# Whole loads for the first block of a graph diffusion layer, x in three pieces, chunks of 1024 columns

## The edit

Loads 0 to 7 are no longer transferred chunk by chunk: load 0 comes in two halves of 512 KB (4 KB to a partition), loads 1 to 7 whole (8 KB to a partition), the last load in four pieces as before. x is laid out with 16 KB to a partition and comes in three pieces: 256 KB ahead of load 0, 768 KB between the halves of load 0, 1024 KB ahead of load 2. Load 0 is worked on in chunks of 512, 512 and 1024 columns, the other loads but the last in chunks of 1024: 131 chunks instead of 142. One unused product after each of the first 14 chunks becomes two after each of the first 7. ScalarE runs one Copy of a single column before it waits for x.

```diff
--- before.py
+++ after.py
@@ -55,17 +55,23 @@
 OWN_AT = [0] + [4] * 7 + [0]
 
 
+PIECE_TABLE = []
+for _load in range(LOADS):
+    _size = LOAD // 2 if _load == 0 else LOAD // 4 if _load == LOADS - 1 else LOAD
+    PIECE_TABLE += [(_load, _start, _size) for _start in range(0, LOAD, _size)]
+
+X_PIECES = [(0, 4), (4, 16), (16, 32)]
+X_AHEAD_OF = [(0, 0), (0, LOAD // 2), (2, 0)]
+
+
 CHUNK = 1024
-SMALL = FIRST_LOAD[1] + 2
-FINE = SMALL + 2
 CHUNK_TABLE = []
 for _load in range(LOADS):
-    _size = CHUNK // 2 if _load < SMALL or _load == LOADS - 1 else CHUNK
-    CHUNK_TABLE += [(_load, _start, _size) for _start in range(0, LOAD, _size)]
+    _sizes = [CHUNK // 2, CHUNK // 2, CHUNK] if _load == 0 else [CHUNK // 2] * 4 if _load == LOADS - 1 else [CHUNK] * 2
+    CHUNK_TABLE += [(_load, sum(_sizes[:_i]), _size) for _i, _size in enumerate(_sizes)]
 CHUNKS = len(CHUNK_TABLE)
 CHUNKS_THROUGH = [sum(entry[0] <= load for entry in CHUNK_TABLE) for load in range(LOADS)]
 FIRST_CHUNK = [sum(entry[0] < load for entry in CHUNK_TABLE) for load in FIRST_LOAD]
-PER_X = FIRST_CHUNK[1] // XG
 
 
 def block_of_load(load):
@@ -89,6 +95,16 @@
     b = block_of_load(load)
     at = load - FIRST_LOAD[b]
     return 0 if at == OWN_AT[b] else at + 1 if at < OWN_AT[b] else at
+
+
+def x_group(c):
+
+    load, start, size = CHUNK_TABLE[c]
+    return (group_of_load(load) * (LOAD // WIDTHS[0]) + start // WIDTHS[0]) // XT
+
+
+def begins_x(c):
+    return c < FIRST_CHUNK[1] and (c == 0 or x_group(c) != x_group(c - 1))
 
 
 def plan():
@@ -166,9 +182,9 @@
         turn_ps = ps("turn_ps", [P, OT, 512])
 
         raw_loaded = [sem(f"raw_loaded{k}") for k in range(RAW)]
-        first_loaded = [sem(f"first_loaded{k}") for k in range(CHUNKS_THROUGH[FINE - 1])]
-        last_loaded = [sem(f"last_loaded{k}") for k in range(CHUNKS - CHUNKS_THROUGH[LOADS - 2])]
-        x_loaded = [sem(f"x_loaded{g}") for g in range(XG)]
+        first_loaded = [sem(f"first_loaded{k}") for k in range(2)]
+        last_loaded = [sem(f"last_loaded{k}") for k in range(4)]
+        x_loaded = [sem(f"x_loaded{k}") for k in range(len(X_PIECES))]
         spectrum_loaded = sem("spectrum_loaded")
         out_stored = sem("out_stored")
         zeros_ready = sem("zeros_ready")
@@ -207,10 +223,13 @@
             load, start, size = CHUNK_TABLE[c]
             return raw[:, load % RAW, start:start + size]
 
-        def x_raw(g):
-
-            per = XG // X_SLOTS
-            return raw[:, RAW - X_SLOTS + g // per, g % per * XT * C:(g % per + 1) * XT * C]
+        def x_raw(first, end):
+
+            per = NT // X_SLOTS
+            return raw[:, RAW - X_SLOTS + first // per, first % per * C:(first % per + end - first) * C]
+
+        def x_raw_group(g):
+            return x_raw(g * XT, (g + 1) * XT)
 
         def split_chunk(parts, c):
             return parts[:, c % SPLIT, :CHUNK_TABLE[c][2]]
@@ -221,11 +240,11 @@
 
         def loaded(load, start):
 
-            if load < FINE:
-                return first_loaded[[entry[:2] for entry in CHUNK_TABLE].index((load, start))], 16
+            if load == 0:
+                return first_loaded[start * 2 // LOAD], 16
             if load == LOADS - 1:
-                return last_loaded[start * 2 // CHUNK], 16
-            before = [k for k in range(FINE, load) if k % RAW == load % RAW]
+                return last_loaded[start * 4 // LOAD], 16
+            before = [k for k in range(1, load) if k % RAW == load % RAW]
             return raw_loaded[load % RAW], 16 * (len(before) + 1)
 
         def spectrum(parts, kt):
@@ -240,30 +259,22 @@
 
         @block.sync
         def _(sp):
-            def load_chunk(c):
-                load, start, size = CHUNK_TABLE[c]
-                sp.dma_start(raw_chunk(c), adj[load][:, start:start + size]).then_inc(loaded(load, start)[0], 16)
-
-            for c in range(FIRST_CHUNK[1]):
-                if c % PER_X == 0:
-                    g = c // PER_X
-                    sp.dma_start(x_raw(g), x[g]).then_inc(x_loaded[g], 16)
-                load_chunk(c)
-            for load in range(FIRST_LOAD[1], LOADS):
+            for load, start, size in PIECE_TABLE:
+                if (load, start) in X_AHEAD_OF:
+                    k = X_AHEAD_OF.index((load, start))
+                    first, end = X_PIECES[k]
+                    sp.dma_start(x_raw(first, end), x[:, first * C:end * C]).then_inc(x_loaded[k], 16)
                 if RAW - X_SLOTS <= load < RAW:
 
                     sp.wait_ge(x_lo_ready, (load - (RAW - X_SLOTS) + 1) * XG // X_SLOTS)
-                if load >= RAW:
+                if load >= RAW and start == 0:
 
                     sp.wait_ge(a_lo_ready, CHUNKS_THROUGH[load - RAW])
                     b = block_of_load(load - RAW)
                     if load - RAW == own_load(b):
                         sp.wait_ge(turned, FIRST_KT[b + 1])
-                if load < FINE or load == LOADS - 1:
-                    for c in range(CHUNKS_THROUGH[load - 1], CHUNKS_THROUGH[load]):
-                        load_chunk(c)
-                else:
-                    sp.dma_start(raw[:, load % RAW], adj[load]).then_inc(loaded(load, 0)[0], 16)
+                sp.dma_start(raw[:, load % RAW, start:start + size], adj[load][:, start:start + size]
+                             ).then_inc(loaded(load, start)[0], 16)
 
             sp.wait_ge(rows_ready_dve, OT // 2)
             sp.dma_start(out[:, OT // 2:], out_sb[:, OT // 2:]).then_inc(out_stored, 16)
@@ -280,9 +291,13 @@
 
         @block.scalar
         def _(act):
+
+            act.wait_ge(eps_ready, 1)
+            act.activation(std[:, :1], eps_sb[:], ACT.Copy)
+
             def split_x_high(g):
-                act.wait_ge(x_loaded[g], 16)
-                act.activation(x_hi[:, g * XT:(g + 1) * XT].rearrange("p n c -> p (n c)"), x_raw(g),
+                act.wait_ge(x_loaded[[g * XT < end for first, end in X_PIECES].index(True)], 16)
+                act.activation(x_hi[:, g * XT:(g + 1) * XT].rearrange("p n c -> p (n c)"), x_raw_group(g),
                                ACT.Copy).then_inc(x_hi_ready, 1)
 
             def split_high(c):
@@ -316,8 +331,8 @@
             for c in range(-AHEAD, CHUNKS):
                 h = c + AHEAD
                 if h < CHUNKS:
-                    if h < FIRST_CHUNK[1] and h % PER_X == 0:
-                        split_x_high(h // PER_X)
+                    if begins_x(h):
+                        split_x_high(x_group(h))
                     split_high(h)
                 if c == 2:
                     act.wait_ge(ident_ready, 1)
@@ -357,7 +372,7 @@
             def split_x_low(g):
                 dve.wait_ge(x_hi_ready, g + 1)
                 part = slice(g * XT, (g + 1) * XT)
-                dve.tensor_tensor(x_lo[:, part].rearrange("p n c -> p (n c)"), x_raw(g),
+                dve.tensor_tensor(x_lo[:, part].rearrange("p n c -> p (n c)"), x_raw_group(g),
                                   x_hi[:, part].bitcast(F32).rearrange("p n c -> p (n c)"),
                                   ALU.subtract).then_inc(x_lo_ready, 1)
 
@@ -393,8 +408,8 @@
             for c in range(-AHEAD, CHUNKS):
                 h = c + AHEAD
                 if h < CHUNKS:
-                    if h < FIRST_CHUNK[1] and h % PER_X == 0:
-                        split_x_low(h // PER_X)
+                    if begins_x(h):
+                        split_x_low(x_group(h))
                     split_low(h)
                 if c == 1:
                     dve.wait_ge(spectrum_loaded, 32)
@@ -436,7 +451,7 @@
                 hi, lo = split_chunk(a_hi, c), split_chunk(a_lo, c)
                 pe.wait_ge(a_hi_ready, c + 1)
                 if b == 0:
-                    pe.wait_ge(x_lo_ready, c // PER_X + 1)
+                    pe.wait_ge(x_lo_ready, x_group(c) + 1)
                 if c == FIRST_CHUNK[b] and b >= 2:
 
                     pe.wait_ge(y_copied, b - 1)
@@ -497,7 +512,8 @@
                 first_products(c)
                 if c < FIRST_CHUNK[1] - 2:
 
-                    pe.matmul(yt_ps[:], x_hi[:, 0], x_hi[:, :XT].rearrange("p n c -> p (n c)"), start=True, stop=True)
+                    for i in range(2):
+                        pe.matmul(yt_ps[:], x_hi[:, 0], x_hi[:, :XT].rearrange("p n c -> p (n c)"), start=True, stop=True)
                 if c == FIRST_CHUNK[1] // 2:
                     add_x()
                 for kt in beside["turn"].get(c, []):
@@ -522,7 +538,7 @@
     def dram(name, shape, kind):
         return nc.dram_tensor(name, shape, F32, kind=kind).ap()
 
-    heat_layernorm(nc, dram("x", [XG, P, XT, C], "ExternalInput"), dram("adj", [LOADS, P, LOAD], "ExternalInput"),
+    heat_layernorm(nc, dram("x", [P, NT * C], "ExternalInput"), dram("adj", [LOADS, P, LOAD], "ExternalInput"),
                    dram("evals", [P, KT], "ExternalInput"), dram("t", [P, 1], "ExternalInput"),
                    dram("out", [P, OT, C], "ExternalOutput"))
     return nc
@@ -538,7 +554,7 @@
```

(2 more changed lines are left out.)

## The program it belongs to

```python
def reference(x, adj, evals, t):            # x 4096x128, adj 4096x4096, evals 4096, t 1; all float32
    t_eff = jnp.clip(t[0], 1e-08, None)
    x_spec = jnp.einsum('nk,nc->kc', adj, x)
    coefs = jnp.exp(-evals * t_eff)[:, None]
    out = jnp.einsum('nk,kc->nc', adj, coefs * x_spec)
    return _layernorm(x + out, axis=-1)      # over the 128 channels, eps 1e-5, no weights
```

## Where the time went without the edit

| | |
|---|---|
| time, median of 3 | 259.15 us |
| profiled execution: time, span of the slowest core | 258.29 us, 256.7 us |
| spans of the 8 cores | 250.4 to 256.7 us |
| TensorE (PE) busy | 233.7 us, 91% |
| VectorE (DVE) busy | 192.3 us, 75% |
| ScalarE (ACT) busy | 168.5 us, 66% |
| HBM read | 69.22 MB, 271 GB/s over the span |
| adj transfers of 1024, 512, 256 KB | 55, 4, 28 |
| x transfers of 256 KB | 8 |

### Profiler output for the unedited kernel

One profiled execution on the slowest core, in us unless ns is written; L12 is line 12 of the kernel. 1 busy time (PEld: TensorE's weight loads), 2 busy tenths in 40 slices (PEclk: granted clock), 3 DMA queues, 4 the chain that ended last, 5 costly groups with the idle time before them and its releaser, 6 DMA issues.

```text
span 256.7 us, 4013 instructions; the slowest of 8 cores (250.4 to 256.7 us)
## 1 busy us (share of the span) xinstructions
PE 233.7 (91%) x1152; PEld 190.9 (74%) x1152; DVE 192.3 (75%) x215; ACT 168.5 (66%) x210; POOL 1.9 (1%) x8
## 2 busy tenths in 40 slices
PE   4599967799959999999999999999999999999971
PEld 2487744568748888888888888888888888889950
DVE  1377856477998898988799779986898699965313
ACT  2379666466876787777777667866787578755112
POOL 2000000000000000000000000000000000000000
PEclk9799999999979999999999999999999999999998
DMA  6999999999999999999999999998999899600001
GB/s 86 281 272 239 293 267 342 325 341 347 338 347 340 345 340 343 345 338 324 346 311 350 306 315 296 342 347 267 313 317 351 286 281 315 223 0 4 0 0 45
DMA packets 14053, 69.75 MB, mean 272 GB/s; under 512 B 1600, under 2 KB 1872, under 8 KB 6992
## 3 DMA queue, kind: packets, MB, share of 16 engines
q1 hardware_dynamic: 13824, 69.34, 83.2%
q0 software_dynamic: 64, 0.02, 0.2%
q10 hardware_dynamic: 144, 0.13, 0.2%
HBM read 69.22 MB, written 0.26 MB: 271 GB/s over the span
## 4 chain that ended last, share of the span: by engine, by line
PE 70%; DMA 16%; SPq 8%; issue 2%; ACT 1%; DVE 1%; ACTq 0%; DVEq 0%
PE y_ps L444 19%; PE y_ps L448 19%; PE y_ps L445 18%; DMA raw<-adj 16%; SPq L245 5%; PE turn_ps L469 4%; SPq L250 3%; PE o_ps L486 3%; PE o_ps L490 3%; PE o_ps L487 3%; PE yt_ps L479 2%; ACT a_hi L293 1%; DVE a_lo L366 0%; ACT y_sb L347 0%; DVE stats L412 0%
## 5 line engine op out<-in xcount | busy, mean ns | idle before, releaser
L366 DVE TENSOR_TENSOR a_lo<-raw,a_hi 128x1024 fp32r<-128x1024 f32 (+1 forms) x142 | 156.2, 1118 | 45.0 <-ACT a_hi L293 41.9
L293 ACT ACTIVATE a_hi<-raw 128x1024 fp32r<-128x1024 f32 (+1 forms) x142 | 136.1, 973 | 65.0 <-PE y_ps L448 38.1
L444 PE MATMUL y_ps<-a_hi,x_hi 128*128 128x512 f32 (+1 forms) x288 | 108.3, 382 | 9.9 <-ACT a_hi L293 9.5
L445 PE MATMUL y_ps<-a_hi,x_lo 128*128 128x512 f32 (+1 forms) x288 | 105.0, 370 | 0.0
L448 PE MATMUL y_ps<-a_lo,x_hi 128*128 128x512 f32 (+1 forms) x288 | 84.1, 375 | 0.8 <-DVE a_lo L366 0.5
L444 PEld LDWEIGHTS y_ps<-a_hi,x_hi 128*128 128x128 f32 x288 | 55.2, 192 | 22.6 <-issue 14.0
L448 PEld LDWEIGHTS y_ps<-a_lo,x_hi 128*128 128x128 f32 x288 | 51.8, 191 | 13.9 <-issue 4.7
L445 PEld LDWEIGHTS y_ps<-a_hi,x_lo 128*128 128x128 f32 x288 | 55.4, 192 | 8.5
L371 DVE TENSOR_TENSOR at_lo<-turn_ps,at_hi 128x512 fp32r<-128x512 f32 x32 | 21.9, 684 | 0.0
L300 ACT ACTIVATE at_hi<-turn_ps 128x512 fp32r<-128x512 f32 x32 | 18.6, 580 | 1.3 <-PE turn_ps L469 1.3
L469 PE MATMUL turn_ps<-ident,raw 128*128 128x128 f32 x128 | 19.2, 272 | 0.0
(11 more groups left out here) (38 smaller groups left out, 51.1 us busy)
## 6 DMA issues: line engine op xcount, KB each, us to landing
raw<-adj SPq DMA_DIRECT2D x55, 1024.0 KB, 21.4
raw<-adj SPq DMA_DIRECT2D x28, 256.0 KB, 8.5
raw<-x SPq DMA_DIRECT2D x8, 256.0 KB, 7.7
raw<-adj SPq DMA_DIRECT2D x4, 512.0 KB, 13.0
out<-y_sb SPq DMA_DIRECT2D x1, 128.0 KB, 1.9
out<-y_sb ACTq DMA_DIRECT2D x1, 128.0 KB, 2.0
evals_sb<-evals POOLq DMA_DIRECT2D x1, 16.0 KB, 6.1
t_sb<-t POOLq DMA_DIRECT2D x1, 0.5 KB, 7.8
```

The costliest lines, as they stand in the source:

```text
L293: act.activation(split_chunk(a_hi, c), raw_chunk(c), ACT.Copy).then_inc(a_hi_ready, 1)
L366: dve.tensor_tensor(split_chunk(a_lo, c), raw_chunk(c), split_chunk(a_hi, c).bitcast(F32), ALU.subtract).then_inc(a_lo_ready, 1)
L444: pe.matmul(y, x_hi[:, n], hi[:, columns], start=c == FIRST_CHUNK[b] and i == 0, stop=False)
L445: pe.matmul(y, x_lo[:, n], hi[:, columns], start=False, stop=False)
```

## On the chip

Change in run time: -2.5%.

The changed kernel takes 251.19 us (median of 4 runs, 250.84 to 251.96) against 258.64 us (257.56 to 259.23) for the kernel before in the same comparison: a ratio of 0.9745, 95% interval 0.9702 to 0.9787, or 7.45 us less. The spans of the cores are 244.5 to 249.3 us, where they were 250.4 to 256.7.

A forecast was written before the change was run, and what follows sets the result against it. TensorE was taken to set the end from about 74 us on, held up before by loads; loads up to 6.6 us sooner, less 0.5 us given back, left about 6 us: 253.0 us, range 250.0 to 257.0.

The forecast's parts named there:

- TensorE sets the end from about 74 us on, and loads that land sooner pull the stretch forward: Waits up to about 74 us: sooner loads in the first 72 us pull forward TensorE's stretch, busy 169.12 of 177 us.
- Loads land up to 6.6 us sooner, since the rate rises to that of the later stretch: Loads of 8 to 40 us: 8.67 MB at 342 instead of 271 GB/s take 25.4 us, landing up to 6.6 us sooner.
- The gain is that of larger transfers with longer runs to a partition: First 72 us: 512 KB and 1 MB transfers replace 256 KB ones (2 KB to a partition), raising 271 GB/s to 342.
- Larger chunks cost a little: Block 0: coarser steps, regained by TensorE only where data is ahead; part of 0.5 us given back.
- The later first product is mostly made good by the earlier table load: Start: first product waits about 0.75 us more for 256 + 512 KB; moving the 1.28 us table load hides most.
- About 0.5 us is given back, and the clock of 72 to 80 us is left open: First product, coarser block 0 and other cores cost 0.5 us, leaving about 6; whether clock 0.79 remains is open.
- The way to the other side: longer idling, a lower clock, and a rate that does not rise: Blocks 0 and 1: TensorE idles longer, low clock exceeds 8 us, rate stays; near 261 us; slower by over 0.5%: 0.05.

## Review

### Why the prediction was right in time and wrong in its cause

**The main cause.** The kernel is faster because load 15, the fourth load of block 2, lands sooner, and most of that comes from where the transfers read. Before, a transfer of adj for loads 0 to 5 took 128 strips of 2 KB that lie 8 KB apart in memory (4 KB for loads 6 and 7); now each of loads 1 to 7 is one contiguous block. In the kernel before, with nothing changed but that each of the pieces is laid out contiguously, the time fell from 260.22 to 254.33 us (ratio 0.9793, interval 0.9753 to 0.9834), some three quarters of what all the new transfers bring by themselves (0.9725, 250.62 us against 258.27). A transfer lands in 16 parts, and ScalarE waits for the last of them. With that layout the last part of load 15 landed at 65.62 instead of 69.52 us, on average over the cores, though the first landed later (63.22 instead of 61.48): the strips cost time mainly by leaving some parts of a load far behind. The remaining quarter is not split further; the order of x gave no measurable part of it alone (0.9981).

**TensorE sets the end from about 74 us on, and loads that land sooner pull the stretch forward.** Right. On core 3 the copy of y of block 1, held up by load 15, moved from 72.34 to 65.91 us, and the span from 256.4 to 249.3.

**Loads land up to 6.6 us sooner, since the rate rises to that of the later stretch.** Right in size, and in part by luck. On core 3 the rate between 8 and 40 us rose from 287 to 338 GB/s, and the copy of y moved by 6.67 us on average over the cores. But the 6.6 us were worked out on core 2, which had the lowest rate of all (271). Over the eight cores the rate rose from 297 to 342 GB/s on average, which by the same working is an estimate of 4.2 us. The rest goes with the parts of load 15, which landed within 3.75 us of each other instead of 8.04.

**The gain is that of larger transfers with longer runs to a partition.** This is the step that failed. It took the slow stretch for the cost of transfers of 256 KB with 2 KB to a partition, because small transfers and the low rate stood in the same rows. The changed kernel with 36 transfers of 256 and 512 KB and runs of 2 and 4 KB, in contiguous blocks, took 250.44 us (ratio 0.9669), no longer than with large ones (251.19, 0.9745). Long runs do raise the rate, to 342 GB/s between 8 and 40 us, against 320 with short runs in as few transfers and 316 with short runs in 36. They bring the first part of load 15 sooner, but the time did not need that. "DMA: Bandwidth & Descriptors" of the Trainium skill (Rules for kernel authors) asks for at least 1 MiB per transfer for the most bandwidth. In this kernel, with several transfers queued, 36 small ones moved 316 GB/s where 12 large ones with runs as short moved 320. The same page (Latency and other measured facts) has a row on copies slowed by the distance in memory between the rows of a tile, measured at distances of 512 KiB and more, and advises to lay tiles out contiguously. These runs agree in kind at 8 KB, with 260.22 us against 254.33.

**Larger chunks cost a little.** They cost nothing measurable: the new chunks over the old transfers took 258.38 us against 258.27. Block 0 does run worse in the changed kernel. Its y is copied at 37.34 instead of 34.67 us on core 3, TensorE waits 3.5 us for the rounded identity with which it adds x, and it has a clock of 0.79 from 8 to 40 us. But with that identity made at the start the kernel took 252.27 us (ratio 0.9739), and TensorE waited 3.1 us for the copy of y at 66.58 us instead.

**The later first product is mostly made good by the earlier table load.** Not so, and it did not matter. On core 3 the table load of ScalarE moved from 4.09 to 1.83 us, but ScalarE then waited 5.22 us for the first half of load 0 and rounded it at 9.85 us. The first product came at 10.73 us instead of 9.88, and on average over the cores at 9.18 instead of 8.03. Like the rest of block 0 it lies ahead of the wait for load 15.

**About 0.5 us is given back, and the clock of 72 to 80 us is left open.** This is the mis-sized term. On core 3 TensorE reached the transposes behind that copy 5.33 us sooner, as it now arrives later than the copy, so 1.1 of the 6.43 us were given back. But it no longer idled there (2.96 us before), its clock stayed at 1.00 instead of 0.79 (of the two levels, 2.4 GHz instead of 1.2 GHz for part of the stretch), and that returned 1.7 us: 5.33 + 1.7 = 7.0, the change of the span on core 3. Forecast for the kernel's time were 6.15 us less, measured 7.45.

**The way to the other side: longer idling, a lower clock, and a rate that does not rise.** TensorE did idle in longer pieces at first, and on core 3 its clock was 0.79 from 8 to 40 us instead of 1.00. But the rate did rise, and between 40 and 80 us TensorE did not idle at all.

What stays open is why strips 8 KB apart leave some parts of a load behind. Total bytes don't show it: by 72 us the kernel with contiguous pieces alone had moved 21.65 MB to a core and the kernel before 21.56, means over the cores. Load 15 is a whole contiguous transfer in both, so it seems that the lag was carried over from the transfers ahead of it. Nor was it tested how many strips, or which distance, it takes: in the changed kernel the halves of load 0 and the pieces of x are still strips, 8 and 16 KB apart, and load 15 has little of the lag.

### What to carry to other kernels

When small pieces are slow to load, ask three things apart: how long a run is, how many transfers there are, and how far the runs of one transfer lie apart in memory. If the host lays out the data, make every piece that is one transfer one contiguous block; then it can stay small. Look at when the last part of a load lands, and not only at the bytes moved. And before an early stall is mended, look for the next wait that depends on data alone, as the load-bound copy at 66 us here: a loss ahead of it costs nothing until TensorE comes later than the data.

### What was unexpected

- Strips of 2 and 4 KB at a distance of 8 KB, in the first 8 MB of adj of a kernel that reads 69 MB, cost 5.89 us of 260.22. The same strips side by side, in transfers as small, did not.
- The strips hardly changed how many bytes had come by 72 us, but the 16 parts of a load that came long after them landed 8.04 us apart instead of 2.40.
- Cutting a transfer by partitions is far worse than cutting it by columns: 232 GB/s on core 3 with the DMA engines busy at 1.02, and 264.23 us, against 250.44 us with about as many transfers over all 128 partitions.
- A wait of about 3 us cost some 1.7 us more behind it through the clock. Before the change the rest of the program took 183.1 to 183.3 us on the six cores where the clock fell there and 181.6 on the other two. But the fall does not always come: with contiguous pieces alone, two cores waited 2.76 and 3.10 us and kept their clock.
